# Softmax sums inverted by a VectorE reciprocal in place of a logarithm and an exponential on ScalarE

## The diff under test

The two ScalarE operations (`Lb` = logarithm of the sums, then `Rb` = exponential of its negative) go away with the tile `Lb` and one semaphore. In their place VectorE takes `Rb` = reciprocal of the sums, 128 x 256 float32, straight from the `su` bank. For blocks 0 to 27 it is put in VectorE's list at the end of the iteration in which the block's last sums are computed; for the last four blocks right ahead of the `ao` multiplication. The first `su` product of the next block now waits for that reciprocal.

```diff
--- before.py
+++ after.py
@@ -421,7 +421,6 @@
         sinT = at("sinT", o_cs + 4 * K, [128, S], BF16)
         EZ = at("E", o_E, [128, 6, 1024], BF16)
         E = [EZ[:, i, :].rearrange("p (a b) -> p a b", a=2) for i in range(5)]
-        Lb = [at("Lb", o_E + (12 + i) * K, [128, 256], F32) for i in range(2)]
         Rb = [at("Rb", o_E + (14 + i) * K, [128, 256], F32) for i in range(2)]
         ao = [at("ao", o_ao + i * K, [128, 512], BF16) for i in range(2)]
         wqk = [at("wqk", o_wqk + i * 4 * K, [128, 8, 256], BF16) for i in range(2)]
@@ -495,8 +494,7 @@
         s_exp = sem("exped")
         s_mask = sem("masked")
         s_at = sem("attended")
-        s_ln = sem("sums_read")
-        s_rb = sem("inverse")
+        s_ln = sem("inverse")
         s_ao = sem("ao_ready")
         s_aost = sems("ao_stored", 2)
         s_tern = sem("tern_unit")
@@ -880,13 +878,6 @@
                     a, z = ps[0][2], ps[-1][2] + 512 - ps[-1][1]
                     on(e.activation(E[s % NE][:, :, a:z], SC[s % 2][:, :, a:z], AF.Exp, bias=-CSTAB, scale=0.125),
                        s_sc, s + 1).then_inc(s_exp, 1)
-                for q in (2 * it - 2, 2 * it - 1):
-                    if 0 <= q < NSTEP and is_last(q):
-                        n = block_of(q)
-                        on(e.activation(Lb[n % 2], SU[:, 0:256], AF.Ln), s_at, q + 1).then_inc(s_ln, 1)
-                        if n >= 2:
-                            sy.wait_ge(s_ao, n - 1)
-                        on(e.activation(Rb[n % 2], Lb[n % 2], AF.Exp, scale=-1.0), s_ln, n + 1).then_inc(s_rb, 1)
                 for f in range(*P.fill[it]):
                     if f % 8 == 7:
                         proj_copy(8 + f // 8)
@@ -1036,7 +1027,12 @@
                 on(e.tensor_tensor(ao[p].rearrange("p (d q) -> p d q", d=2),
                                    AV[p].rearrange("p (d q) -> p d q", d=2),
                                    Rb[p].unsqueeze(1).broadcast_to([128, 2, 256]), ALU.mult),
-                   s_rb, n + 1).then_inc(s_ao, 1)
+                   s_ln, n + 1).then_inc(s_ao, 1)
+
+            def inverse(n):
+                if n >= 2:
+                    sy.wait_ge(s_ao, n - 1)
+                on(e.reciprocal(Rb[n % 2], SU[:, 0:256]), s_at, block_end[n] + 1).then_inc(s_ln, 1)
 
             def put_wo(q):
                 L = P.load_of[("wo", q)]
@@ -1082,6 +1078,8 @@
                 for c, w in P.at(P.rope, k):
                     rope(c, w)
                 for n in P.at(P.norm, k):
+                    if n >= 28:
+                        inverse(n)
                     norm(n)
                 for q in P.at(P.wo, k):
                     put_wo(q)
@@ -1102,6 +1100,9 @@
                     threshold(m)
                 for k in P.slots[it]:
                     run_slot(k)
+                for q in (2 * it - 2, 2 * it - 1):
+                    if 0 <= q < NSTEP and is_last(q) and block_of(q) < 28:
+                        inverse(block_of(q))
             for k in P.tail:
                 run_slot(k)
 
```

## The program it belongs to

```python
def layer(x, w_qkv, w_out, w_gate, w_up, w_down):
    # x: 8 x 2048 x 1024, float32
    q, k, v = heads(x @ w_qkv)              # 16 heads of 64
    q, k = rope(q), rope(k)
    scores = where(causal, q @ k.T / 8, lowest)
    attn = softmax(scores, axis=-1)          # exp(s) / sum(exp(s))
    x = layernorm(x + (attn @ v) @ w_out)
    gate = silu(bitlinear(x, w_gate))        # 4096 wide
    up = bitlinear(x, w_up)
    return layernorm(x + bitlinear(gate * up, w_down))

def bitlinear(x, w):
    return act_quant(x) @ weight_quant(w)    # rows to 8-bit steps, weights to -1, 0, 1 times mean(abs(w))
```

## Where the time went without the edit

| | value |
|---|---|
| time, median of 3 runs | 1196.03 us (1192.88 to 1200.0) |
| the profiled execution's own time | 1195.53 us |
| its span on the slowest core | 1193.9 us |
| TensorE busy | 1120.0 us (94%) |
| VectorE busy | 705.4 us (59%) |
| ScalarE busy | 602.0 us (50%) |
| 285 to 380 us, inside attention: TensorE, VectorE, ScalarE busy | 86.73, 73.52, 81.78 of 95 us |
| 600 us to the end: TensorE, VectorE, ScalarE busy | 588.06, 295.27, 205.69 of 594 us |
| granted TensorE clock | 0.988 of full speed |

### One profiled run, no edit

How to read it: one execution, slowest core, us unless ns; L and a number is a source line. 1 busy time by engine, 2 the same in 40 slices (tenths; PEclk the granted TensorE clock), 3 DMA queues, 4 the chain that set the end, 5 groups by cost and what they waited for, 6 DMA issues and landing times.

```text
span 1193.9 us, 22460 instructions; the slowest of 8 cores (1184.5 to 1193.9 us)
## 1 busy us (share of the span) xinstructions
PE 1120.0 (94%) x8838; PEld 515.5 (43%) x8838; DVE 705.4 (59%) x999; ACT 602.0 (50%) x815; POOL 114.4 (10%) x186
## 2 busy tenths in 40 slices
PE   3997889899889878999999999999999999999998
PEld 1443444444444433444444444444444444444443
DVE  2368787677778644788864554554554554543443
ACT  3337678788888887244443433433433433432300
POOL 3011223122331230000000000000000000000000
PEclk9999999999999998999999999999999999999999
DMA  9999999976999984677783443444443433332472
GB/s 281 311 332 329 280 298 325 305 252 192 331 317 334 301 276 135 208 216 215 196 191 100 115 104 100 115 104 100 112 106 100 110 82 98 82 89 71 115 155 75
DMA packets 152983, 225.56 MB, mean 189 GB/s; under 512 B 108144, under 2 KB 112368, under 8 KB 137520
## 3 DMA queue, kind: packets, MB, share of 16 engines
q1 hardware_dynamic: 149040, 214.28, 60.8%
q0 software_dynamic: 3840, 9.84, 3.0%
HBM read 148.19 MB, written 46.53 MB: 163 GB/s over the span
## 4 chain that ended last, share of the span: by engine, by line
PE 76%; DMA 9%; ACT 8%; DVE 2%; issue 2%; POOL 2%; SPq 0%; POOLq 0%; DVEq 0%
PE sc L780 37%; PE av L802 16%; PE pj L611 6%; ACT E L881 6%; PE pj L729 5%; PE av L704 4%; PE sc L657 4%; PE sc L802 2%; DMA ring<-wqk 2%; DMA ring<-wg 2%; DMA ring<-wv 2%; PE su L704 2%; DMA ring<-wu 1%; POOL E L1237 1%; DVE part L993 1%
## 5 line engine op out<-in xcount | busy, mean ns | idle before, releaser
L881 ACT ACTIVATE E<-sc 128x1024 bf16<-128x1024 f32 (+1 forms) x288 | 263.5, 980 | 46.0 <-PE sc L657 45.7
L904 ACT ACTIVATE sg<-sc,st 128x512 bf16<-128x512 f32 x128 | 87.8, 686 | 332.1 <-PE sc L780 331.9
L780 PE MATMUL sc<-TU,xqT 128*128 128x512 fp8e4 x1024 | 241.9, 379 | 0.0
L780 PE MATMUL sc<-TG,xqT 128*128 128x512 fp8e4 x1024 | 241.9, 379 | 0.0
L802 PE MATMUL av<-TD,hqT 128*128 128x512 fp8e4 x896 | 195.7, 379 | 0.0
L1126 DVE TENSOR_TENSOR h<-sc,sg 128x512 f32<-128x512 f32 x128 | 88.3, 690 | 162.0 <-PE sc L780 153.2
L780 PEld LDWEIGHTS sc<-TU,xqT 128*128 128x128 bf16 x1024 | 100.2, 98 | 120.8
L780 PEld LDWEIGHTS sc<-TG,xqT 128*128 128x128 bf16 x1024 | 100.2, 98 | 120.8
L611 PE MATMUL pj<-xT,wqk 128*64 128x512 bf16 (+1 forms) x928 | 131.9, 395 | 19.7 <-DVE xT L969 18.1
L802 PEld LDWEIGHTS av<-TD,hqT 128*128 128x128 bf16 x896 | 87.7, 98 | 105.7
L657 PE MATMUL sc<-QK,QK 64*128 64x512 bf16 (+3 forms) x640 | 96.7, 356 | 25.6 <-ACT E L881 18.2
(11 more groups left out here) (88 smaller groups left out, 867.1 us busy)
## 6 DMA issues: line engine op xcount, KB each, us to landing
ring<-wg SPq DMA_DIRECT2D x28, 1024.0 KB, 16.6
ring<-wu SPq DMA_DIRECT2D x28, 1024.0 KB, 10.9
ring<-wd SPq DMA_DIRECT2D x16, 1024.0 KB, 10.6
dstg<-wd SPq DMA_DIRECT2D x16, 1024.0 KB, 6.9
hqs<-hq SPq DMA_DIRECT2D x64, 256.0 KB, 3.1
ring<-wqk SPq DMA_DIRECT2D x8, 1024.0 KB, 12.9
ring<-xu SPq DMA_DIRECT2D x8, 1024.0 KB, 24.8
swp<-QK POOLq DMA_DIRECT2D x64, 128.0 KB, 8.2
```

What stands on the lines that cost most here:

```text
L780: ins = e.matmul(bank[n % 2], xqT[t % 2][:, kc, :], W[:, n, kc * 512:(kc + 1) * 512], start=(kc == 0), stop=(kc == 7))
L881: on(e.activation(E[s % NE][:, :, a:z], SC[s % 2][:, :, a:z], AF.Exp, bias=-CSTAB, scale=0.125), s_sc, s + 1).then_inc(s_exp, 1)
L904: on(e.activation(sg[n % 2], G[n % 2], AF.Silu, scale=col(t, 19)), s_g, i + 1).then_inc(s_sg, 1)
```

## Measured

The edit cost 2.0% of the run time.

The kernel after the change took 1222.72 us (median of 4 runs, 1222.34 to 1223.44) against 1198.01 us for the kernel before (median of 4, 1192.88 to 1202.06). The ratio is 1.0204, with a 95% interval of 1.0179 to 1.0228: 24.7 us slower.

A forecast was written before the change was run, and what follows sets the result against it. TensorE's in-order work in attention was taken to set the end, with the sums bank on the path. Terms 42 + 10 - 8 - 10 = 34 us slower gave 1230 us, range 1203 to 1256, with chance 0.75 for slower by over 0.5%.

The forecast's parts named there:

- What holds TensorE in attention moves the end: Attention, 95 to 480 us: TensorE works in order, so its stalls move the end; feed-forward has no room to recover them.
- The reciprocal was put at 2.2 us: VectorE, once per block: 9 ns more per element than a multiplication, over 256 elements; 70 us more over 32 blocks.
- The stall of a punctual reciprocal: Sums bank, each block: the next products come 0.88 us after reading begins, so TensorE stands 1.3 us, 42 us in all.
- VectorE's lateness: Reciprocals in attention: added load and 2.3 us weight units ahead make some late, perhaps 0.3 us per block, 10 us.
- the mean idle time of VectorE before the scaling: VectorE idle 48.1 us before the scaling, taken to mean it will mostly be in time for the reciprocal too.
- The gain on ScalarE: Attention: 26 us of ScalarE operations removed; only exponentials coming sooner counts, at most about 18.2 us; 10 us taken back.
- A further 8 us: TensorE in attention: some of the stall replaces waits for exponentials that were there anyway, about 8 us off.
- the sum 52 - 18 = 34 us: Whole change: 42 us stall plus 10 us lateness, less 8 us replaced waits and 10 us ScalarE gain, 34 us slower.

## Afterwards

### Why the prediction was right, and which terms were off

The forecast was 1230 us, slower by 34 us; measured were 1222.72 us, slower by 24.7 us. Direction and mechanism held.

The main cause: there is one PSUM bank for the softmax sums, and TensorE may not start the next block's sums before the reader of the last ones is done. The change gave that reader's part to VectorE, which needs 1.753 us in place of ScalarE's 0.38 us and which comes when its list lets it. TensorE stood 39.5 us for it on one core (26 waits), and the feed-forward part began 24.9 us later. With the sums copied out by ScalarE, and the same reciprocals still on VectorE, the kernel took 1193.33 us: the loss was gone. With 56.0 us of the same reciprocals merely added to VectorE it took 1197.12 us against 1197.49: load alone costs nothing that can be measured.

Point by point:

- What holds TensorE in attention moves the end, and the feed-forward part gives nothing back: right. From the first to the last gate product it was 638.7 us before and 638.6 after.
- The reciprocal was put at 2.2 us, worked out from the 9 ns by which a reciprocal of one element exceeded a multiplication. It took 1.753 us. A copy of the same shape took 0.418 us, so the surcharge is (1753 - 418) / 256 = 5.2 ns per element: a difference between two instructions of one element is no price per element. The Trainium skill, page "VectorE: DVE Perf Modes", section "First, the fixed hardware budget", says that a reciprocal runs its divide steps with a repeat count of 8. With the 0.96 GHz of its section "Specifications", and if that were eight cycles per element, 256 elements would take 2.13 us, an estimate; the trace shows less, and the trace decides.
- The stall of a punctual reciprocal was put at its length less the 0.88 us that TensorE stays away from the bank, 1.3 us for each of 32 blocks, 42 us in all. The rule was right: with the measured length it gives 0.87 us, and where VectorE itself waited for the sums the stall was 0.86 us at most. But it stood at 26 blocks only, and at some of them for less. The 20 waits of up to 2 us sum up to 39.5 - 23.9 = 15.6 us. If 0.87 us of each long wait is put down to the length as well, the length's part is 20.8 us. Either way this term was the most out of size.
- VectorE's lateness was put at 10 us. The six long waits sum up to 23.9 us, or 18.7 without 0.87 us of each for the length. The prediction named the weight units ahead of the reciprocal as one reason, 2.3 us each, and that was right, but it took them one at a time: at the end of the first block eight stand in a row, 17.63 us, and that one wait took 10.45 us. The other five long waits stand behind the rotary operations, which it did not name. It looked at the mean idle time of VectorE before the scaling (48.1 us in all) and took it for punctuality in general. In the kernel before VectorE was late at the first block, too, but TensorE waited only 2.85 us for it, at the `av` products.
- The run in which VectorE first copies the sums out, in 0.418 us, divides the two: it was some 10 us faster than the changed kernel, and 18 to 19 us slower than the run in which ScalarE does the copy. The length of the reading and the lateness both count.
- The gain on ScalarE was put at 10 us. With no inverse work on either engine the kernel took 1193.11 us, 4.4 us less than before: ScalarE's 26 us were mostly hidden.
- A further 8 us were taken off because part of the stall would replace waits for exponentials. In the kernel after these waits had fallen from 18.2 to 10.9 us, by 7.3 us, and that one fall has to serve both this term and the one before, 18 us together. But TensorE's other idle time shrank by 15.4 us more, which no term named, 22.7 us in all.
- Not foreseen: with the stalls TensorE's mean granted clock in attention was 0.94 in place of 0.97 on this core, and the same products took 8.1 us more of busy time. With the stalls gone, in the run with the copy on ScalarE, it went back: 332.5 us on the mean of eight cores, against 339.6 with the stalls and 332.3 before.

So the sum 52 - 18 = 34 us became 39.5 - 22.7 + 8.1 = 24.9 us. The path and the direction were foreseen. That the forecast came as close as it did is partly luck: the length's part was too high and the lateness too low, and the clock was left out while too little was taken off for other waits.

### What to carry to other kernels

Before work is moved to another engine, ask what resource the old place of the work gave back and how soon. An operation that reads a single-buffered PSUM bank should be short and stand in the list of an engine that is at that point anyway; a slow operation then follows from a copy in SBUF, off the path. Here a 0.38 us copy on ScalarE made a 1.75 us VectorE reciprocal free. When judging whether an engine will be in time, look at its arrival at each occurrence, not at its mean idle time, and read what its list has ahead of each: 6 of 26 waits made 60% of the stall, and one, behind eight weight reductions in a row, a quarter.

### What the runs showed of the hardware

The reciprocal of 128 x 256 float32 on VectorE took 1753 ns from PSUM and 1749 ns from SBUF. The source makes no difference at this length.

TensorE's granted clock fell during a long stall and stayed low for a while behind it. Core 4 of the kernel after, around the 10.45 us wait that ends at 114.2 us (columns as in the stretches above):

```profile
106.00:108.00 2.00, 0.00 (x0) 0.00 (x0) 2.00 (x2) 0.00 (x0) 0.00 (x0) 0.50 0.87 320
100.00:114.00 14.00, 3.77 (x64) 1.90 (x62) 14.00 (x8) 4.36 (x5) 0.41 (x1) 0.71 0.97 341
114.00:118.00 4.00, 3.78 (x28) 1.36 (x28) 3.99 (x4) 0.20 (x1) 0.00 (x0) 0.50 1.01 342
118.00:122.00 4.00, 4.00 (x48) 1.73 (x48) 0.04 (x1) 3.28 (x5) 1.04 (x2) 0.82 0.99 346
122.00:126.00 4.00, 3.25 (x70) 1.55 (x66) 2.50 (x3) 3.11 (x4) 1.95 (x4) 1.00 0.56 180
```

TensorE stood still from 103.8 us on. From 106 us to 118 us it was granted the lower level, 0.50 of full speed (1.2 of 2.4 GHz); for the last 4 us of these it was working again. Ten projection products of 512 columns took 2.35 us there; from 120.7 us on, at the full clock, sixteen took 1.92 us. In the kernel before, TensorE had such a dip as well, at 0.57 from 122 to 126 us, after 4 us with 0.36 us of work. Over attention the mean granted clock of this core was 0.94 after and 0.97 before. Which of the 26 stalls cost clock beyond this one was not sorted out.

Left open: a second set of sums, so that the next block need not wait at all, was not tried, and neither was another order of VectorE's list, with the first reciprocal ahead of the eight reductions. Nor was the split between the reciprocal's length and VectorE's lateness measured without the 13.4 us of copies that the split itself adds.
